# A decoder layer on one core: output projection, routing and experts in one block, and offsets by two-tensor operations

## The chip, the core and the metric

The kernel runs on one core of one Trainium2 chip. The metric is the device time of one execution in microseconds; the time given for a kernel is the median of its runs. The engines are TensorE (PE; PEld its weight loads), VectorE (DVE), ScalarE (ACT), GpSimd (POOL), and SyncE (SP), which issues most DMAs.

## The reference

The input is x of 4 x 1024 tokens with 512 features (D), float32. One layer is two residual parts:

```
x = x + attention(layernorm(x))     # 16 heads, 8 key heads, the top 40% of keys by a routing weight
x = x + experts(layernorm(x))
```

```
def experts(xf):                    # 64 experts, top 6, capacity 128, inner size 352
    scores = softmax(xf @ gate_w.T)
    gate_vals, idx = top_k(scores, 6)
    # each expert takes its first 128 tokens
    h = silu(xe @ w1) * (xe @ w3); ye = h @ w2
    routed = sum over a token's experts of gate * ye
    z = silu(xf @ sw1.T) * (xf @ sw3.T) @ sw2.T      # shared, 2 x 352 inner
    return routed + z
```

The attention ends in `out @ Wo + bo`, with Wo of 512 x 512.

## The kernel before

All large products are taken in pieces: an operand is split into a high part (`copy` to a reduced type, on ACT) and a low part (a subtraction with two tensors, on DVE or POOL), and three matmuls (high x high, low x high, high x low) give one product. Each stage is one block in which every engine runs its own hand-written order of instructions, and semaphores tie them. Stages end with a barrier, after which the semaphores are cleared. There are five functions.

1. `normalise_and_route` (from L127), the first stage: 8 blocks of 512 tokens. Per block DVE takes statistics (L221), ACT the root, DVE the reciprocal (L228) and the offset, minus the mean times the reciprocal (L230), one `scalar_tensor_tensor` on 128 x 4 numbers. ACT then normalises three of the block's four tiles (L268) with scale and offset, and POOL the fourth (L200) from mean and reciprocal, as soon as the reciprocal is there. TensorE turns the tiles (L320), ACT and DVE take high and low parts (L299, L237). POOL also takes the low parts of the weights for queries, keys and values in four blocks (L69, 1024 columns), each after its tile. DVE works through the blocks in order.
2. `project_and_rank` and 3. `attend`, which the change leaves alone.
4. `project_out_and_route` (from L1145): eight halves of 512 tokens (n = 0 to 7), and two steps more that only drain. In step n TensorE projects four tiles of half n (L1434 to L1436), and between them turns the normalised rows of half n-1 (L1454), multiplies them with the gate weights (L1463), turns the order of half n-2 (L1473) and the logits of half n-1 (L1481). POOL adds the bias to x ahead of the projection (L1375), DVE adds the projection (L1290), takes statistics (L1292, L1364), reciprocal (L1298) and offset (L1300), splits the next half's attention (L1285), and ranks half n-2: logits out (L1311), the top eight (L1314), the negated maximum (L1318, a `tensor_scalar`), the hits of the chosen experts (L1322, L1325), the order (L1327), the gates (L1336). ACT takes the root (L1392), the normalised rows (L1397), xt (L1402), exponentials (L1406), logits (L1413) and order (L1418). SP stores x1, rows, xt, gates and orders, and loads the halves.
5. `feed_forward` (from L1487): a sequence of 128 steps, each one expert (64, routed) or one half of the shared inner size for one tile of 128 tokens (32 tiles x 2, shared). The first `BEFORE` = 20 steps are shared, and the other 44 shared ones are spread evenly between the routed ones (R R s R R s R s ...). In step i TensorE does the rise (up-projections, L1877), turns h of step i-1 (L1906), does the fall (down-projection, L1912 to L1914) of step i-2, and turns a gathered expert's rows (L1942). ACT takes high parts and silu (L1821), DVE the low parts of weights (L1672, L1677), h (L1728) and y (L1715). Before step 0, all eight high and low parts of the shared up weights (ACT L1781, DVE L1662) and six of the shared down weights (L1787, L1667) are taken, 704 and 512 columns each. POOL takes the low part of each token tile (L1624), gathers the experts' rows (L1632), and scatters the results with an addition in DRAM (L1639), y for each expert and z for each tile; each scatter waits for the one before. DVE ranks the tokens of all experts in 16 rounds (L1686), one in each of steps 0 to 15, which the first gather needs.

`decoder_layer_kernel` (from L1978) calls the five, and lays out SBUF by hand in `Region`s, but for `feed_forward`, which takes its own tensors after the others are freed.

## Time and profile before

| | |
|---|---|
| median of 3 runs | 1920.04 us (1914.69 to 1923.27) |
| the profiled execution | 1924.22 us, its span 1922.4 us |
| mean granted TensorE clock | 0.971 |
| busy: PE, DVE, ACT, POOL | 93%, 69%, 53%, 45% of the span |
| DMA | 339.68 MB, mean 177 GB/s |
| output projection and routing | from about 875 to 1043 us |
| experts | from about 1060 us to the end |

The page gives one profiled execution; times of rows are from its start. A timeline row is the start, the duration and the instructions run together (x4: four of them), then in brackets how long the engine stood idle before and what released it.

### The profile page before, as it was taken

Reading aid. Unit: us, or ns where it says so; the run is one execution under the profiler, and the core shown is the slowest. Engines: PE = TensorE matmul, PEld = TensorE weight load, DVE = VectorE, ACT = ScalarE, POOL = GpSimd, SP = SyncE. Lnnn points to the kernel's source line nnn. Section 1 sums busy time; section 2 is a strip of 40 time slices with the busy share of each in tenths; the row PEclk is TensorE's granted clock in tenths of the full one; section 3 lists DMA queues with packets and bytes.
Section 4 is the critical chain, followed back from the end, with each engine's and each line's share of the span. In section 5 each row is a group of like instructions: output and inputs, shape, how many; then the busy total and the mean of one; then the engine's idle time right before and its main releaser. Section 6 shows DMA issues by size and latency. Waiting matters only on the chain. (4 is left out here: it accounts for less than half of the span.)

```text
span 1922.4 us, 28024 instructions
## 1 busy us (share of the span) xinstructions
PE 1794.2 (93%) x10057; PEld 1384.3 (72%) x10057; DVE 1333.6 (69%) x2349; ACT 1027.1 (53%) x1909; POOL 867.3 (45%) x790
## 2 busy tenths in 40 slices
PE   5899988999999999998994899999999999999997
PEld 4688865555555555546662899999899999989996
DVE  7699856566566556644985886777777777767774
ACT  5555544555555555553664323665566656555653
POOL 3378777666666666433230123333333434334332
PEclk9899997999999999999997899999999999999998
DMA  6155674343343343226875623889798978988884
GB/s 219 32 177 172 204 220 101 91 96 74 89 102 81 81 99 89 60 68 207 298 259 211 178 44 104 260 240 277 241 271 259 282 241 264 271 253 249 267 255 81
DMA packets 169866, 339.68 MB, mean 177 GB/s; under 512 B 22432, under 2 KB 75424, under 8 KB 160096
## 3 DMA queue, kind: packets, MB, share of 16 engines
q1 hardware_dynamic: 143424, 280.09, 46.0%
q0 software_dynamic: 25600, 57.70, 13.9%
q8 instruction: 81, 1.33, 0.3%
q14 instruction: 57, 0.47, 0.1%
q10 hardware_dynamic: 704, 0.10, 0.0%
HBM read 240.32 MB, written 95.19 MB: 175 GB/s over the span
## 5 line engine op out<-in xcount | busy, mean ns | idle before, releaser
L884 DVE TENSOR_REDUCE c_mx<-c_unit 128x2 f32<-128x832 f32 x256 | 253.0, 1020 | 211.4 <-PE c_unit L1046 210.9
L968 ACT ACTIVATE c_e<-c_ps 128x512 f32<-128x512 f32 x416 | 244.7, 602 | 244.4 <-PE c_ps L1060 217.3
L1672 DVE TENSOR_TENSOR f_w_low<-f_raw,f_w_high 128x704 fp32r<-128x704 f32 x256 | 220.7, 909 | 58.1 <-ACT f_w_high L1801 58.1
L853 POOL TENSOR_TENSOR c_es<-c_e 128x512 f32<-128x512 f32 x128 | 166.9, 1328 | 167.9 <-ACT c_e L968 167.9
L1639 POOL DMA_INDIRECT out<-f_y,f_row_at x64 | 120.3, 1880 | 255.1 <-DMA out<-f_y,f_row_at 124.4
L115 POOL DMA_INDIRECT ahead_rows<-kv_scratch,ahead_rowidx x208 | 198.2, 953 | 58.6 <-issue 55.5
L1801 ACT CAST f_w_high<-f_raw 128x704 fp32r<-128x704 f32 x256 | 185.3, 782 | 55.9 <-PE f_up L1877 55.6
L1821 ACT ACTIVATE f_silu<-f_up 128x352 f32<-128x352 f32 x128 | 59.2, 463 | 204.7 <-PE f_up L1877 204.7
L1877 PE MATMUL f_up<-f_sup_high,f_xs_high 128*128 128x352 f32 x512 | 130.4, 337 | 21.4 <-DVE f_sup_low L1662 16.2
L1677 DVE TENSOR_TENSOR f_w_low<-f_raw,f_w_high 128x512 fp32r<-128x512 f32 (+1 forms) x192 | 132.1, 708 | 22.2 <-ACT f_w_high L1809 22.2
L1639 POOL DMA_INDIRECT out<-f_z,f_token_at x32 | 51.3, 1605 | 189.6 <-DMA out<-f_y,f_row_at 131.3
L1877 PE MATMUL f_up<-f_sup_low,f_xs_high 128*128 128x352 f32 x512 | 126.2, 328 | 0.0
L1877 PE MATMUL f_up<-f_sup_high,f_xs_low 128*128 128x352 f32 x512 | 126.0, 328 | 0.0
L1809 ACT CAST f_w_high<-f_raw 128x512 fp32r<-128x512 f32 (+1 forms) x192 | 114.2, 626 | 21.6 <-PE f_py L1914 20.4
L1877 PE MATMUL f_up<-f_w_high,f_xr_high 128*128 128x352 f32 x512 | 125.6, 326 | 0.0
L1877 PE MATMUL f_up<-f_w_high,f_xr_low 128*128 128x352 f32 x512 | 123.8, 323 | 0.0
L1877 PE MATMUL f_up<-f_w_low,f_xr_high 128*128 128x352 f32 x512 | 123.8, 323 | 0.0
L1728 DVE TENSOR_TENSOR f_h<-f_silu,f_up 128x352 f32<-128x352 f32 x128 | 66.3, 518 | 69.5 <-ACT f_silu L1821 68.2
L1624 POOL TENSOR_TENSOR f_xs_low<-f_xraw,f_xs_high 128x512 fp32r<-128x512 f32 x32 | 46.5, 1454 | 138.0 <-ACT f_xs_high L1793 117.7
L1877 PEld LDWEIGHTS f_up<-f_sup_high,f_xs_high 128*128 128x128 f32 x512 | 89.9, 193 | 24.2 <-issue 22.6
L426 POOL TENSOR_TENSOR b_rot<-b_qkc,b_qks 128x256 f32<-128x256 f32 (+1 forms) x120 | 71.4, 617 | 57.9 <-DVE b_qks L520 55.6
L1079 PE MATMUL c_pout<-c_e,c_v 128*32 128x512 f32 x768 | 97.0, 608 | 0.0
(247 smaller groups left out, 4595.9 us busy)
## 6 DMA issues: line engine op xcount, KB each, us to landing
f_raw<-w SPq DMA_DIRECT2D x64, 1408.0 KB, 6.8
f_raw<-w SPq DMA_DIRECT2D x64, 512.0 KB, 7.4
kv_scratch<-b_kvrow SPq DMA_DIRECT2D x32, 512.0 KB, 3.1
f_raw<-w SPq DMA_DIRECT2D x64, 192.0 KB, 8.8
qh_scratch<-b_qh SPq DMA_DIRECT2D x32, 256.0 KB, 2.7
ql_scratch<-b_ql SPq DMA_DIRECT2D x32, 256.0 KB, 2.3
ahead_q<-qh_scratch SPq DMA_DIRECT2D x32, 256.0 KB, 4.2
c_q<-qh_scratch SPq DMA_DIRECT2D x32, 256.0 KB, 4.4
```

The lines of the kernel that those rows point to most:

```text
L115: nc.gpsimd.indirect_dma_start(self.rows[:, g % 2, n], None, t["kv"][0:(g * 4 // HEADS + 1) * S * KV_HEADS], bass.IndirectOffsetOnAxis(sel ...
L426: engine.tensor_tensor(heads(rot[:, u, cols])[:, :, a:a + DH // 2], heads(qkc[:, u, cols])[:, :, a:a + DH // 2], heads(qks[:, u, cols])[:, ...
L853: nc.gpsimd.tensor_tensor(es[:, u, j], e[:, u, j], e[:, u, 4 + j], ALU.add).then_inc(added, 1)
L884: nc.vector.tensor_reduce(mx[:, h, 2 * m:2 * m + 2, j], unit_of("scores", g, h, p)[:, :, 0:SLOTS], AX_X, ALU.max).then_inc(s1_read, 1)
L968: nc.scalar.activation(e[:, tt % 2, n], ps[at % 2][:], ACT.Exp, scale=SCALE).then_inc(exp_done, 1)
L1079: nc.tensor.matmul(pout[head_rows(j), :], v[:, s, j * FULL + c], e[:, tt % 2, 4 * c + j], start=(c == 0), stop=False)
L1639: nc.gpsimd.indirect_dma_start(t["out"], bass.IndirectOffsetOnAxis(rows[:, what[1]:what[1] + 1], 0), source, None, compute_op=ALU.add).the ...
L1672: nc.vector.tensor_tensor(w13[1][:, at], raw13[:, r % 2, k], w13[0][:, at].bitcast(F32), ALU.subtract).then_inc(w13_low, 1)
L1677: nc.vector.tensor_tensor(w2[1][rows, at], raw2[rows, r % 2, c], w2[0][rows, at].bitcast(F32), ALU.subtract).then_inc(w2_low, 1)
L1801: nc.scalar.copy(w13[0][:, chunk % RING13], raw13[:, r % 2, k]).then_inc(w13_high, 1)
L1809: nc.scalar.copy(w2[0][rows, chunk % RING2], raw2[rows, r % 2, c]).then_inc(w2_high, 1)
L1877: done = nc.tensor.matmul(up[i % 2][:, part, 0:INTER], x, w[:, cols], start=first, stop=last)
```

## The change

- The two functions `project_out_and_route` and `feed_forward` become one block. The first becomes a class, `OutputStage`, that hands each engine its pieces as functions, and `project_out_and_feed_forward` calls them. The order inside output steps 0 to 7 stays. The two draining steps go: their pieces are laid between the first steps of the experts. The barrier and SP's waits for stores between the stages go, and SP waits for all stores after step 9, before the order is loaded.
- TensorE: after the eight output steps, it waits for the last add, then rise 0, turns of half 7's rows, its gate logits, rise 1, turned logits, order of half 6, and so on, as in the diff.
- The shared weights' low parts (`low_sup`, `low_sdown`) move from DVE to POOL. The up weights' high parts are taken by ACT after output steps 4, 5 and 6 (3, 3 and 2 of them) and their low parts by POOL behind the bias of halves 4, 5 and 6. Token tiles 0 and 1 are split ahead of the shared down weights. SP loads the weights and tiles between output steps.
- The sixteen rounds begin at step 5, and 25 shared steps stand ahead of the first routed one (20 before), so that 39 instead of 44 are spread between the routed ones.
- The x1 store is issued when the add is done, ahead of the row store, and no longer after the normalised rows. The identity is not loaded a second time.
- The offset, in the first stage and in the output stage, is two `tensor_tensor` operations (mean x reciprocal, then zero minus that) with a semaphore between, in place of one `scalar_tensor_tensor`. The negated maximum is a `tensor_tensor` (zero minus the maximum) in place of a `tensor_scalar`.
- SBUF for the experts is laid out by hand over what the output stage no longer needs; `raw13` and `y` are two tensors each.

The core of the diff, in the order of the file:

```diff
-                nc.vector.scalar_tensor_tensor(out=offset[:, n % SLOTS], in0=mv[:, n % SLOTS, :, 0], scalar=-1.0, in1=rs[:, n % SLOTS],
-                                               op0=ALU.mult, op1=ALU.mult).then_inc(offset_set, 1)
+                nc.vector.tensor_tensor(shift[:, n % SLOTS], mv[:, n % SLOTS, :, 0], rs[:, n % SLOTS], ALU.mult).then_inc(shifted, 1)
+                dve.wait_ge(shifted, n + 1)
+                nc.vector.tensor_tensor(offset[:, n % SLOTS], zero[:], shift[:, n % SLOTS], ALU.subtract).then_inc(offset_set, 1)
...
+            nc.vector.memset(zero[:], 0.0).then_inc(eps_set, 1)
+            dve.wait_ge(eps_set, 2)
...
@@ the output stage @@
...
                 if 1 <= n <= HALVES:
+                    sp.wait_ge(added, tiles)
+                    sp.dma_start(x1_dram[b1, u1], x[u1][:]).then_inc(x1_stored[u1], 16)
                     sp.wait_ge(normed, tiles)
                     sp.dma_start(row_dram[b1, u1][:, :, 0:D], xrow[:, u1]).then_inc(row_stored[u1], 16)
-                    sp.dma_start(x1_dram[b1, u1], x[u1][:]).then_inc(x1_stored[u1], 16)
...
-                nc.vector.scalar_tensor_tensor(out=offset[:], in0=mv[:, :, 0], scalar=-1.0, in1=rs[:], op0=ALU.mult, op1=ALU.mult).then_inc(offset_set, 1)
-
-            def rank(b, u, n, first):
+                nc.vector.tensor_tensor(shift[:], mv[:, :, 0], rs[:], ALU.mult).then_inc(shifted, 1)
+                dve.wait_ge(shifted, n + 1)
+                nc.vector.tensor_tensor(offset[:], zero[:, 0:4], shift[:], ALU.subtract).then_inc(offset_set, 1)
...
-                nc.vector.tensor_scalar(nmax[:], best[:, :, 0], -1.0, None, ALU.mult).then_inc(nmax_done, 1)
+                nc.vector.tensor_tensor(nmax[:], zero[:, 0:4], best[:, :, 0], ALU.subtract).then_inc(nmax_done, 1)
...
@@ joined function @@
...
-    BEFORE = 20
+    RANK_FROM = 5
+    BEFORE = RANK_FROM + 20
...
+        SUP_OF_STEP = {4: range(0, 3), 5: range(3, 6), 6: range(6, 8)}
...
@@ SP @@
...
+            step, all_stored = out.sync(sp)
+            for n in range(3):
+                step(n)
+            load13(0, t["sw13"][0])
+            step(3)
+            step(4)
+            load13(1, t["sw13"][1])
+            step(5)
+            sp.wait_ge(out.xt_stored[0], 16)
             load_x(0)
-            load13(0, t["sw13"][0])
             load_x(1)
-            load13(1, t["sw13"][1])
-            sp.dma_start(ident[:], t["ident"]).then_inc(consts, 16)
+            step(6)
+            step(7)
+
+            sp.wait_ge(out.projected, TILES)
             load2(0, t["sw2"][0])
             load2(1, t["sw2"][1])
+            step(8)
+            for tile in range(2):
+                sp.wait_ge(xs_low, tile + 1)
+                load_x(tile + 2)
+            step(9)
+            all_stored()
             for half in range(2):
                 sp.dma_start(order[half * EXPERTS:(half + 1) * EXPERTS],
                              t["order"][:, 2 * half:2 * half + 2].rearrange("e b u s -> e (b u s)")).then_inc(order_in, 16)
             sp.dma_start(slot[:], t["slot"]).then_inc(consts, 16)
             sp.dma_start(token_row[:], t["token_row"]).then_inc(consts, 16)
-            for r in range(2):
-                sp.wait_ge(sup_low, KD * (r + 1))
-                load13(r, t["w13"][r])
-                sp.wait_ge(sdown_low, 3 * (r + 1))
-                load2(r, t["w2"][r])
             for i in range(STEPS):
                 tile, after, before = tile_begun(i + 1), routed(i + 1), routed(i - 2)
-                if i == 0:
-                    sp.wait_ge(xs_low, 1)
-                    load_x(2)
-                if tile is not None and tile + 2 < TILES:
+                if i in (6, 12):
+                    r = i // 6 - 1
+                    sp.wait_ge(sup_low, KD * (r + 1))
+                    load13(r, t["w13"][r])
+                    sp.wait_ge(sdown_low, 3 * (r + 1))
+                    load2(r, t["w2"][r])
...
@@ POOL @@
...
+            def low_sup(part, k):
+                pool.wait_ge(sup_high, KD * part + k + 1)
+                nc.gpsimd.tensor_tensor(sup[1][:, part, k], raw13[part][:, k], sup[0][:, part, k].bitcast(F32), ALU.subtract).then_inc(sup_low, 1)
+
+            def low_sdown(part, c):
+                pool.wait_ge(sdown_high, 3 * part + c + 1)
+                rows = chunk_rows(c)
+                nc.gpsimd.tensor_tensor(sdown[1][rows, part, c], raw2[rows, part, c], sdown[0][rows, part, c].bitcast(F32), ALU.subtract).then_inc(sdown_low, 1)
+
+            add_bias = out.gpsimd(pool)
+            for n in range(4):
+                add_bias(n)
+            for n in range(4, 7):
+                add_bias(n)
+                if n == 6:
+                    add_bias(7)
+                for m in SUP_OF_STEP[n]:
+                    low_sup(*divmod(m, KD))
             low_xs(0)
-            pool.wait_ge(padded, 3)
+            low_xs(1)
+            for part in range(2):
+                for c in range(3):
+                    low_sdown(part, c)
...
@@ VectorE @@
...
-                if here:
+                if here and i >= 2:
                     multiply(i)
-                if 1 <= i <= STEPS:
+                if 2 <= i <= STEPS:
                     low_ht(i - 1)
-                if i < ROUNDS:
-                    rank(i)
-                if i == ROUNDS - 1:
+                if i == 2:
+                    gate_rows(HALVES - 1)
+                if RANK_FROM <= i < RANK_FROM + ROUNDS:
+                    rank(i - RANK_FROM)
+                if i == RANK_FROM + ROUNDS - 1:
...
+            out_step, normalise_out, clear_ranked, rank_experts, gate_rows = out.vector(dve)
+            for n in range(HALVES):
+                out_step(n)
             nc.vector.memset(h[:, :, INTER:], 0.0).then_inc(padded, 1)
-            for k in range(KD):
-                low_sup(0, k)
-            for k in range(KD):
-                low_sup(1, k)
-            for c in range(3):
-                low_sdown(0, c)
-            for c in range(3):
-                low_sdown(1, c)
-            dve.wait_ge(consts, 48)
-            nc.vector.tensor_copy(token_at[:], token_row[:]).then_inc(padded, 2)
-            for i in range(STEPS + 3):
+            normalise_out(HALVES - 1)
+            clear_ranked()
+            rank_experts(HALVES - 2)
+            multiply(0)
+            gate_rows(HALVES - 2)
+            multiply(1)
+            low_ht(0)
+            clear_ranked()
+            rank_experts(HALVES - 1)
+            for i in range(2, STEPS + 3):
+                if i == RANK_FROM:
+                    dve.wait_ge(consts, 32)
+                    nc.vector.tensor_copy(token_at[:], token_row[:]).then_inc(padded, 2)
...
@@ ScalarE @@
...
+            out_step, normalise_out, take_xt, exponentials, take_logits, take_order = out.scalar(act)
+            for n in range(4):
+                out_step(n)
+            for n in range(4, 7):
+                out_step(n)
+                for m in SUP_OF_STEP[n]:
+                    high_sup(*divmod(m, KD))
+            act.wait_ge(out.later_low, HALVES - 1)
             high_xs(0)
-            for k in range(KD):
-                high_sup(0, k)
-            for k in range(KD):
-                high_sup(1, k)
+            high_xs(1)
+            out_step(7)
+            normalise_out(HALVES - 1)
+            exponentials(HALVES - 2)
+            take_xt(HALVES - 1)
+            gate(0)
+            take_logits(HALVES - 1)
             for c in range(3):
                 high_sdown(0, c)
+            gate(1)
+            take_order(HALVES - 2)
+            high_ht(0)
             for c in range(3):
                 high_sdown(1, c)
-            for i in range(STEPS + 3):
+            exponentials(HALVES - 1)
+            for i in range(2, STEPS + 3):
...
@@ TensorE @@
...
+            out_step, turn_rows, gate_logits, turn_order, turn_logits = out.tensor(pe)
+            for n in range(HALVES):
+                out_step(n)
+            pe.wait_ge(out.added, TILES)
+            rise(0)
+            turn_rows(HALVES - 1)
+            gate_logits(HALVES - 1)
+            rise(1)
+            turn_logits(HALVES - 1)
+            turn_order(HALVES - 2)
+            turn_h(0)
+            for i in range(2, STEPS + 2):
                 if i < STEPS:
                     rise(i)
-                if 1 <= i <= STEPS:
+                if i == 3:
+                    turn_order(HALVES - 1)
+                if i <= STEPS:
                     turn_h(i - 1)
-                if i == ROUNDS:
+                if i == RANK_FROM + ROUNDS:
                     pe.wait_ge(listed, 2)
                     nc.tensor.transpose(px[:, 0:P], lists[:], ident[:]).then_inc(list_turned, 1)
-                if i >= 2:
-                    fall(i - 2)
+                if i == 2:
+                    pe.wait_ge(out.gate_out, HALVES)
+                fall(i - 2)
```

## Rows read from the trace of the kernel before

**Rows 1.** The page: busy time of each engine; TensorE's granted clock in 40 slices

```profile
PE 1794.2 (93%) x10057; PEld 1384.3 (72%) x10057; DVE 1333.6 (69%) x2349; ACT 1027.1 (53%) x1909; POOL 867.3 (45%) x790
...
PEclk9899997999999999999997899999999999999998
```

**Rows 2.** TensorE's timeline across the seam (start us, us, engine, line, what)

```profile
1020.05 0.60 PE L1481 MATMUL d_pl<-ahead_ident,d_lt 128*128 128x128 f32 x4
...
1042.86 0.69 PE L1473 MATMUL d_pk<-ahead_ident,d_order 128*128 128x128 f32 x2 [7.43 <-DVE d_order L1327]
...
1059.77 0.93 PE L1877 MATMUL f_up<-f_sup_high,f_xs_high 128*128 128x352 f32 x2 [16.22 <-DVE f_sup_low L1662]
...
1082.75 0.49 PE L1877 MATMUL f_up<-f_sup_high,f_xs_high 128*128 128x352 f32 x2
...
1083.08 0.49 PE L1877 MATMUL f_up<-f_sup_low,f_xs_high 128*128 128x352 f32 x2
...
1089.04 0.49 PE L1877 MATMUL f_up<-f_sup_high,f_xs_high 128*128 128x352 f32 x2
```

**Rows 3.** Windows at the seam: us; busy (x) of PE, PEld, DVE, ACT, POOL; PEclk; DMA share; GB/s

```profile
1046.00:1060.00 14.00, 0.23 (x1) 0.26 (x2) 3.41 (x5) 3.50 (x6) 1.26 (x1) 0.50 0.82 299
...
1076.00:1080.00 4.00, 4.00 (x17) 4.00 (x17) 4.00 (x4) 0.00 (x0) 0.00 (x0) 0.60 1.00 371
```

**Rows 4.** Windows of two neighbouring blocks of the first stage

```profile
28.42:34.73 6.31, 5.11 (x30) 3.84 (x29) 5.44 (x15) 5.64 (x10) 2.23 (x2) 1.00 0.48 173
...
34.73:43.10 8.37, 5.10 (x27) 4.03 (x26) 7.50 (x14) 5.94 (x11) 4.46 (x3) 0.91 0.38 131
```

**Rows 5.** Window of the routed phase

```profile
1200.00:1500.00 300.00, 297.30 (x1742) 276.21 (x1742) 224.03 (x361) 179.49 (x326) 110.05 (x72) 1.00 0.86 260
```

**Rows 6.** Timelines of VectorE and POOL in the first stage

```profile
13.58 2.58 POOL L200 TENSOR_SCALAR a_x<-a_x,a_mv,a_rs 128x512 f32<-128x512 f32 x1 [2.73 <-DVE a_rs L228]
...
13.59 0.70 DVE L245 TENSOR_TENSOR a_wrl<-a_wr,a_wrh 128x512 fp32r<-128x512 f32 x1
...
28.42 0.16 DVE L230 SCALAR_TENSOR_TENSOR a_offset<-a_mv,a_rs 128x4 f32<-128x4 f32 x1
...
28.48 2.08 POOL L200 TENSOR_SCALAR a_x<-a_x,a_mv,a_rs 128x512 f32<-128x512 f32 x1 [4.19 <-DVE a_rs L228]
...
34.73 2.28 DVE L230 SCALAR_TENSOR_TENSOR a_offset<-a_mv,a_rs 128x4 f32<-128x4 f32 x1
```

**Rows 7.** Source lines L69 and L1781 (ns min/median/max), then timelines of half 6

```profile
L69 POOL TENSOR_TENSOR qkv_low<-a_qkv_raw,qkv_high x4: 2381/2398/2404, 34.6 to 59.7; 128x1024 fp32r<-128x1024 f32 x4
...
L1781 ACT CAST f_sup_high<-f_raw x8: 772/774/779, 1055.5 to 1062.0; 128x704 fp32r<-128x704 f32 x8
...
982.86 0.48 PE L1434 MATMUL d_po<-wo_high,first_high 128*128 128x512 f32 x1
...
987.67 0.69 DVE L1290 TENSOR_TENSOR first_x<-d_po,first_x 128x512 f32<-128x512 f32 x1 [1.47 <-POOL first_x L1375]
```

**Rows 8.** Source lines L1672 and L1624

```profile
L1672 DVE TENSOR_TENSOR f_w_low<-f_raw,f_w_high x256: 874/884/2072, 1179.0 to 1888.6; 128x704 fp32r<-128x704 f32 x128
...
L1624 POOL TENSOR_TENSOR f_xs_low<-f_xraw,f_xs_high x32: 1262/1305/1896, 1051.2 to 1881.0; 128x512 fp32r<-128x512 f32 x32
```

**Rows 9.** TensorE's timeline: the same place of two steps, three routed and two shared apart

```profile
1273.46 0.49 PE L1906 MATMUL f_ph<-f_ident,f_h 128*128 128x128 f32 x3
...
1306.25 0.49 PE L1906 MATMUL f_ph<-f_ident,f_h 128*128 128x128 f32 x3
```

**Rows 10.** The chain of waits in the routed phase (start us, us, what)

```profile
1282.40 5.32 DMA out<-f_z,f_token_at
...
1288.47 5.47 DMA out<-f_y,f_row_at
...
1294.70 9.52 DMA out<-f_y,f_row_at
...
1315.09 4.92 DMA out<-f_z,f_token_at
```

367 lines of the change are left out of this document (192 added, 175 removed).

## The prediction

> **What bounds the kernel now.** I read the page's head first: TensorE is busy 93% of the span, and the slices of its clock show one deep dent, just behind the middle of the span [rows 1]. So the time is TensorE's, and a change can win where it stands idle or at a low clock, or lose where something makes it wait. The dent is the seam between the two functions to be joined. TensorE's timeline there [rows 2]: projection and routing end with a gap of 7.43 us before the last order, then 16.22 us with nothing, ended by VectorE's low part of a shared weight. In that stretch the granted clock is 0.50, and still 0.60 at 1076 to 1080 [rows 3]: the idle stretch is paid for again by twenty microseconds of slow matmuls. The fourth step of the experts begins at 1082.75, the fifth at 1089.04; that is 6.29 us per shared step at full clock.
>
> Next the two other places that the diff touches. In the first stage TensorE is busy 5.1 of 6.3 to 8.4 us [rows 4] and waits for the normalised tiles, which wait for the offset. In the routed phase TensorE is never idle (297.3 of 300 us) [rows 5], and beside it runs a chain of scatters on POOL's queue, each waiting for the one before.
>
> **Part 1: the offset in the first stage.** One instruction with a scalar and two tensors (L230) becomes two with two tensors, with a semaphore between. Eight blocks. Where POOL is free, L230 takes 0.16 us (28.42); at 34.73 it takes 2.28 [rows 6], and at 34.6 begins the first of POOL's four low parts of 2.40 us (L69) [rows 7]. POOL's own normalise (L200, 2.08 us) is released by the reciprocal and starts at 28.48, 0.06 us behind L230's start: today L230 is just ahead of it. The second new instruction cannot be: it is issued some 0.2 us later. Does a two-tensor instruction wait as L230 does? L1672 is one, with both inputs in SBUF: 884 ns normally, 2072 at most, longer by 1.19, nearly a whole POOL low part (L1624, 1305) [rows 8]. So the second instruction waits for L200: +2.05 us. Is it on the path? The block from 28.42 took 6.31 us, the one from 34.73 took 8.37: the 2.1 us wait in the latter came out whole, with TensorE's work the same in both [rows 4]. So 8 x 2.05 = 16.4, with the extra instruction's 0.1 each in some: **+17**. Bounds: if neither waits, four waits of 2.1 go, but POOL's own tile, 2.07 us after its low part, then ends the block hardly earlier, so -1; if the reciprocal is caught as well, +20. I take the value nearest to L1672's row.
>
> What the row shows is a two-tensor instruction made longer by POOL's length. The Trainium skill, "SBUF — State Buffer", section "Who interferes with whom", says the same of VectorE with two SBUF inputs beside a GpSimd instruction that reads SBUF, and speaks against this change. The skill's "VectorE: DVE Perf Modes", on the two-port mode, keeps that mode to single-source instructions; read alone it would make the new form free of POOL, and the time that of the first rival. No run so far has these 128x4 instructions beside L200.
>
> **Part 2: the join.** Before, from the end of half 6's turned logits (1020.65) to the start of the fifth expert step (1089.04) TensorE needed 68.4 us [rows 2]. After, the same work is laid end to end, with the first up-projections in the gaps: rise of step 0 with a short wait for the last add 4.5, turning half 7's rows 5.3 (16 transposes with their waits for ACT), its gates 4.4, rise of step 1 3.9, small turns 0.8, rise 2 3.9, a turn and fall 0 2.3, rise 3 3.9, order 7 with its waits, a turn and fall 1 4.4. A rise is 24 matmuls, two in 0.33 us (1082.75 to 1083.08), so 3.9, and 2.4 of the 6.29 is the rest of a shared step. The terms for half 7's rows and gates are my estimates from its program: 16 transposes and 8 wide matmuls, with one wait each. Sum 33.4: **-35**. What is late next: the order of half 7 needs VectorE's ranking of it, 7.43 us before, now covered by rises 1 to 3 (11.7 us). Bounds: -30 if the ranking reaches past its cover or the clock slips once, -38 with no waits.
>
> SP: the loads of the shared weights and token tiles now stand between the halves' stores; the x1 store comes earlier, ahead of its rows. VectorE's first add of half 6 waits for POOL's bias (987.67 [rows 7]), which waits for the half's x, so a late x shows at once; but the weight loads are issued after the x loads of their steps, so I cost the queue at nothing. Without that cover each microsecond of a late x would be one of the add. The identity's load goes, priced at nothing, as it was beside others. The negated maximum (L1318) costs the same: one small instruction for another.
>
> **Part 3: low and high parts inside halves 4 to 7.** The eight shared low parts leave VectorE (0.88 us for 704 columns, as L1672 [rows 8]) and go to POOL; from POOL's 2398 ns for 1024 columns I estimate 1.69 us for 704 [rows 7]. They queue ahead of the bias of the next half, and wait for ACT's copies, which come after ACT's whole step. So in steps 5 and 6 the first bias ends at 0.4 + 0.7 + 3 x 1.69 + 1.3 = 7.5 us into the step (0.4 is ACT's last copy of the step before; a bias has the size of L1624 and its 1.3 us). Before, step 6 began at 982.86 and its first add at 987.67, 4.8 in: 2.7 late, twice, 5.4. ACT's three copies (0.77 each, with some overlap 2.1) stand ahead of the root on which rows and gates rest, in three steps: 6.3 [rows 7]. And POOL, idle before, is busy 13.5 us more, just where VectorE has two-tensor instructions: the hits (L1322), the split (L1285), the gates (L1336). How long those wait no row shows: at least nothing, at most one low part each for eight parts, 13.5. L1672's row says that such waits happen, its median that most miss; half, 7. Sum **+19**, from +5 (late biases alone) to +25.
>
> **Part 4: the routed phase.** 25 shared steps instead of 20 come before the first routed one, so 39 instead of 44 lie between. TensorE's work is the same, but the scatters (64 of y, with less of z between) must fit in less of it: 64 x 6.73 + 39 x 6.29 = 676 us instead of 708. Now TensorE takes 32.79 us for three routed and two shared steps (1273.46 to 1306.25), and the chain 32.69 for its three y and one z (1282.40 to 1315.09) [rows 9, 10]: no slack that I can see. With issue a z link is 6.1 (to 1288.47) and a y link (26.6 for three) 8.87. The new pattern of five routed and three shared has 5 x 8.87 + 1.5 x 6.1 = 53.5 us of chain and 5 x 6.73 + 3 x 6.29 = 52.5 of TensorE; 1.0 x 12.8 patterns = 13, of which I keep half, since the links take up slack with their length: **+7**. A link's transfer takes 5.47 or 9.52 us [rows 10] with what else the DMA engines carry (busy 0.86 now [rows 5], 0.86 x 708/676 = 0.90 then), so from 0 (more short ones when pressed) to +20 (fewer short ones, last rival).
>
> **Sum.** 17 - 35 + 19 + 7 = +8. The profiled execution took 1924.2 (span 1922.4 and 1.8 around it), 4.2 above the median of 1920.0. 1924.2 + 8 = 1932, and 1920 + 8 = **1928** as median: no change that can be told, since a measurement of this kernel tells some 0.5%, 9.6 us.
>
> **Rivals.**
> - The two-tensor form does not wait for POOL, as the change would have it. Then part 1 is 0 and four waits of 2.1 go, of which at most 1 us shows: 1928 - 17 = 1911. For it: L245, of two tensors, ran in 0.70 us from 13.59, inside POOL's instruction of 13.58, and it was that one which grew, to 2.58 from 2.08 [rows 6]; against it L1672. 0.13.
> - VectorE's instructions in halves 4 to 7 slip between POOL's and the late bias is caught up by the next add: part 3 is +5: 1928 - 14 = 1914. For it: TensorE has two output banks and is seldom short in these steps. 0.15. With the first: 1897, 0.07.
> - The slower side: the scatter chain decides. From the point at which five y and one and a half z links exceed TensorE's 52.5 us, the excess comes back through the two y buffers as idle TensorE. A short y link is 6.2 us with its issue, a long one 10.2, and one in three is short [rows 10]. If one in four is, the mean is 9.2, the chain 5 x 9.2 + 9.2 = 55.2, and 2.7 x 12.8 = 35; with the slack that I took in part 4 (half) 17 to 20 in place of 7: 1928 + 13 = 1941. For it: chain and TensorE tie today, and DMA is at 0.86 [rows 5]. Against: TensorE stood idle for 2.7 us of 300 only. 0.25.
> - The forecast: 0.40.
>
> **Numbers.** 1928 has its own spread of 1919 to 1937: part 2 by 4 either way, part 3 by 6, part 1 by 3, not all on one side. The range 1904 to 1945 takes in 1911, 1914 and 1941 with part of their spread, and leaves the double case and the ends, under 0.2. Faster than 1910.4: the double case and most of the lower half of the first two, 0.20. Slower than 1929.6: the chain's 0.25 less a little, and a third of the forecast's own, 0.38. Between: 0.42.
>
> **What would show it.** Part 1: each of eight instructions for the offset in the first stage at about 2 us in its second half, blocks of 8.4 and 10.4 us instead of 6.31 and 8.37; wrong if both stay at 0.16. Part 2: no idle TensorE over 3 us between half 7 and step 4, clock 1.00 there. Part 3: the first add of halves 5 and 6 at 7.5 us into their steps, released by POOL, and steps of 21 to 25 us instead of 18.9 (982.86 to 1020.65 is two of them). Part 4: TensorE's waits for VectorE's h or for y behind scatters, some 7 us in all, and patterns of 53 us. The forecast is wrong if the first stage is no longer than before, or if steps 4 to 7 keep their 18.9 us.

## The result and the profile after the change

The change made the kernel 0.6% slower: 1927.36 us in the median of five runs (1919.72 to 1931.1) against 1914.69 for the kernel before on the same chip (1912.86 to 1923.27), a ratio of 1.0061 with a 95% interval of 1.0038 to 1.0085. The forecast was 1928, in a range of 1904 to 1945. It was made as 8 us over a median of 1920; the measured difference is 11.7 us (0.61% of 1914.7), with 7 to 16 inside the interval. The profiled execution after took 1925.6 us with a span of 1923.8, so it lies near its median. That of before (1924.2) lies 9.5 above its own median of five, which must be kept in mind when the two traces are subtracted. A ratio compares the means of two kernels; executions in the chip's slower state, over 1.5% longer than a kernel's fastest, are left out of it, though not out of the medians given below.

The page of the kernel after, to be read beside [rows 1]: TensorE is busy for 7.5 us more with the same 10057 matmuls, and of the 40 slices of its clock (48 us each) the 21st and 22nd, 962 to 1058 us, stand at 8 tenths. Before, it was the 22nd and 23rd, at 7 and 8. The 21st lies inside the output projection, where the clock had been full.

```profile
PE 1801.7 (94%) x10057; PEld 1389.5 (72%) x10057; DVE 1341.0 (70%) x2352; ACT 1030.3 (54%) x1911; POOL 871.5 (45%) x804
...
PEclk8899997999999999999988999999999999999998
```

I cut both traces at the same four places of TensorE's program: the first matmul of the output projection, the end of half 6's turned logits, the start of expert step 4 (counting from 0), and TensorE's last matmul. The first stage ends where the next one's first matmul begins. Worked out from the timelines; the first two columns are times from the span's start, the others lengths, all in us:

| profiled execution | stage 1 ends | projection begins | eight halves | seam, to step 4 | step 4 to last matmul |
|---|---|---|---|---|---|
| before | 75.9 | 875.4 | 145.2 | 68.4 | 820.8 |
| after | 77.6 | 874.7 | 167.6 | 35.2 | 833.9 |
| after, second chip | 75.6 | 868.4 | 165.4 | 35.1 | 831.9 |

So the parts are +1.7, +22.4, -33.2 and +13.1 us, 4.0 in sum; the untouched attention stages between took 2.4 less, and the span differs by 1.4. Four other kernels with the old seam, of the experiments below, show it 63.3, 64.2, 64.5 and 65.2 us long: the profiled execution of before had a slow seam by some 4 us. (Their eight halves, where they have the old offset, took 144.7, 144.9 and 145.5, beside 145.2 here, so that a difference of 2 us there can be told for the old order.) Against those the join gained 29, and the sum is +8, inside the measured 7 to 16.

TensorE's timeline of the kernel after across the seam, to be read beside [rows 2]:

```profile
1042.49 0.59 PE L1961 MATMUL f_up<-f_sup_high,f_xs_high 128*128 128x352 f32 x2 [0.20 <-DVE d_x L1287]
...
1047.56 1.09 PE L1464 MATMUL f_up<-ahead_ident,d_xrow 128*128 128x128 f32 x8 [1.00 <-ACT d_xrow L1395]
...
1074.06 0.44 PE L1481 MATMUL f_py<-ahead_ident,d_order 128*128 128x128 f32 x2 [0.36 <-DVE d_order L1327]
...
1077.50 0.49 PE L1961 MATMUL f_up<-f_sup_high,f_xs_high 128*128 128x352 f32 x2
```

The first rise waits 0.20 us where it waited 16.22, and the order of half 7 waits 0.36 where it waited 7.43. Step 4 begins 35.2 us after the logits; 33.4 was the sum. The clock was not at its full level all through: the window around half 7's gate logits (columns as in [rows 3]) shows 0.66, behind two short waits for ScalarE of 1.0 and 2.1 us.

```profile
1050.00:1060.00 10.00, 9.23 (x26) 4.68 (x27) 3.31 (x11) 5.63 (x11) 0.33 (x1) 0.66 0.91 349
```

VectorE and POOL in the first stage of the kernel after, beside [rows 6]:

```profile
29.00 0.16 DVE L232 TENSOR_TENSOR a_shift<-a_mv,a_rs 128x4 f32<-128x4 f32 x1
29.20 0.16 DVE L234 TENSOR_TENSOR a_offset<-a_zero,a_shift 128x4 f32<-128x4 f32 x1
...
35.51 2.28 DVE L232 TENSOR_TENSOR a_shift<-a_mv,a_rs 128x4 f32<-128x4 f32 x1
37.82 0.20 DVE L234 TENSOR_TENSOR a_offset<-a_zero,a_shift 128x4 f32<-128x4 f32 x1
```

```profile
29.07 2.09 POOL L202 TENSOR_SCALAR a_x<-a_x,a_mv,a_rs 128x512 f32<-128x512 f32 x1 [4.38 <-DVE a_rs L230]
35.37 2.40 POOL L69 TENSOR_TENSOR qkv_low<-a_qkv_raw,qkv_high 128x1024 fp32r<-128x1024 f32 x1 [4.21 <-ACT qkv_high L64]
37.76 2.08 POOL L202 TENSOR_SCALAR a_x<-a_x,a_mv,a_rs 128x512 f32<-128x512 f32 x1
```

The second instruction (29.20) ran in 0.16 us in the middle of POOL's normalise (29.07 to 31.16), against the first term of the sum. The first instruction (35.51) waits for POOL's low part as the old instruction did. Over all profiles of this study the first stage ends at 75.6 to 77.6 us with the new form, and at 74.0 to 75.9 with the old: 1.6 us between the means.

The eight halves in one window each, first before and then after:

```profile
875.40:1020.60 145.20, 138.32 (x592) 96.02 (x592) 114.57 (x301) 80.60 (x143) 42.23 (x32) 0.98 0.80 274
```

```profile
874.70:1042.30 167.60, 146.06 (x592) 100.71 (x592) 130.19 (x308) 87.54 (x154) 58.07 (x42) 0.93 0.76 257
```

The same 592 matmuls kept TensorE busy for 7.7 us more, because the granted clock, a mean of its two levels (1.2 and 2.4 GHz), fell from 0.98 to 0.93 of the higher one: about a third of the 22.4 us is slower matmuls, and the other 14.7 are waits. The lower clock stands where TensorE also stood idle: from 1000 to 1010 us it was busy for 7.01 of 10 at a clock of 0.66, from 1020 to 1030 for 6.22 at 0.81. Its waits for ScalarE's normalised rows grew from 3.2 to 11.2 us, and it waited 6.6 us for VectorE's adds, which it had not done before.

VectorE's gates, and what POOL did beside them, all of the kernel after:

```profile
924.94 4.84 DVE L1337 SCALAR_TENSOR_TENSOR d_gates<-d_ex,d_itot,d_mask 128x64 f32<-128x64 f32 x4
...
969.76 5.21 DVE L1337 SCALAR_TENSOR_TENSOR d_gates<-d_ex,d_itot,d_mask 128x64 f32<-128x64 f32 x4
974.89 0.68 DVE L1287 TENSOR_TENSOR first_x<-f_up,first_x 128x512 f32<-128x512 f32 x1
...
1015.29 4.84 DVE L1337 SCALAR_TENSOR_TENSOR d_gates<-d_ex,d_itot,d_mask 128x64 f32<-128x64 f32 x4
```

```profile
924.57 5.12 POOL L1373 TENSOR_TENSOR d_x<-d_x,d_wide 128x512 f32<-128x512 f32 x4 [13.39 <-DMA d_x<-x]
...
954.33 5.00 POOL L1373 TENSOR_TENSOR first_x<-first_x,d_wide 128x512 f32<-128x512 f32 x4 [24.63 <-DMA first_x<-x]
969.83 5.06 POOL L1702 TENSOR_TENSOR f_sup_low<-f_raw,f_sup_high 128x704 fp32r<-128x704 f32 x3 [10.50 <-ACT f_sup_high L1848]
...
1015.00 5.05 POOL L1373 TENSOR_TENSOR d_x<-d_x,d_wide 128x512 f32<-128x512 f32 x4 [10.14 <-DMA d_x<-x]
```

Four gate instructions took 0.87 us in each of the eight halves before, and take 4.84, 5.21 and 4.84 in three of them now. Only the middle group (969.76) meets the low parts: it takes as long as the three that run beside it, which take 5.06, the 1.69 each of the estimate. The add behind it (974.89), which frees TensorE's output bank, is 4.3 us late. The other two groups meet POOL's bias, which reads two tensors as well and which the kernel before had too. There the bias of half 3 began 3.2 us behind the gates (929.13 against 926.00). Now its x is loaded 7 us earlier, measured from the first matmul of the projection (914.79 instead of 922.69), since the x1 store ahead of it no longer waits for the normalised rows, and its bias begins just as the gates do (924.57 against 924.94). So a store issued earlier cost four microseconds of VectorE; no run undoes that edit by itself.

The third row to see is 954.33: POOL stood idle 24.63 us for the x of half 4, which was late. Its load stands in SP's queue (kernel after) behind a weight load of 1.4 MB and an x1 store:

```profile
931.60 0.59 SPq L1609 DMA_DIRECT2D f_raw<-sw  x1
...
934.00 0.61 SPq L1242 DMA_DIRECT2D out<-first_x  x1
...
945.74 0.37 SPq L1219 DMA_DIRECT2D first_x<-x  x1
```

11.7 us lie between the x1 store and the load that waits for it. They were 8.2 in the kernel before, where no weight load stood ahead (for half 5, ahead of which none stands in either kernel, they were 9.8 and are 12.1, so the weights are not all of it):

```profile
933.85 0.51 SPq L1248 DMA_DIRECT2D out<-first_x  x1
...
942.03 0.37 SPq L1225 DMA_DIRECT2D first_x<-x  x1
```

In the routed phase, windows from 1200 to 1850 us, first of the kernel before and then of the kernel after (columns as in [rows 5]):

```profile
1200.00:1850.00 650.00, 644.88 (x3765) 599.28 (x3764) 483.50 (x779) 387.61 (x703) 242.43 (x156) 1.00 0.86 260
```

```profile
1200.00:1850.00 650.00, 636.59 (x3703) 591.50 (x3702) 487.56 (x784) 389.06 (x703) 221.41 (x153) 0.99 0.86 260
```

TensorE did 62 matmuls fewer in the same 650 us, which is some 11 us of work at the pace of before. And what TensorE (from 1090 us) and VectorE's y waited for, kernel after (us in total, times, longest):

```profile
PE f_py L1996 <- issue: 9.7, 4, 2.9
PE f_up L1961 <- POOL f_xs_low L1670: 5.5, 4, 1.9
```

```profile
DVE f_y L1775 <- DMA out<-f_y,f_row_at: 17.6, 4, 4.9
```

TensorE waits four times for y's output bank, which VectorE empties only when the scatter of two experts before has landed. That wait did not exist before. The one for token tiles' low parts did (5.1 us, twice). Its longest now, 1.92 us at 1092.20 (step 6, token tile 3), comes from POOL's queue. The tile's low part stands there behind the first scatter of z, and POOL stood idle 16.42 us for that scatter's token numbers, which SP loads only after the orders (1080.99):

```profile
1089.13 1.63 POOL L1687 DMA_INDIRECT out<-f_z,f_token_at  x1 [16.42 <-DVE f_token_at L1840]
1090.21 1.84 POOL L1670 TENSOR_TENSOR f_xs_low<-f_xraw,f_xs_high 128x512 fp32r<-128x512 f32 x1
```

What the prediction named as signs: VectorE's first add came 8.9 us into the step of half 5 and 7.3 into that of half 6 (7.5 forecast), but POOL released only the second. Steps 4, 5 and 6 took 21.9, 24.3 and 23.8 us, inside the 21 to 25. Step 3 took 21.0 where it had taken 18.5; no term of the sum lay there, but the gates that met the bias do.

### The profile page after: what moved, and what is told of

Its sections match the earlier page's. It is cut to its first block, busy times and chain, and to the rows that moved or that the text cites. A ratio compares the mean times of both kernels' runs of the same rounds, so it can differ in the third digit from the quotient of the medians.

```text
span 1923.8 us, 28030 instructions
## 1 busy us (share of the span) xinstructions
PE 1801.7 (94%) x10057; PEld 1389.5 (72%) x10057; DVE 1341.0 (70%) x2352; ACT 1030.3 (54%) x1911; POOL 871.5 (45%) x804
## 4 chain that ended last, share of the span: by engine, by line
DMA 26%; PE 17%; DVE 4%; issue 3%; POOL 1%; ACT 1%; SPq 0%; POOLq 0%; DVEq 0%; ACTq 0%
DMA out<-f_y,f_row_at 19%; PE f_up L1961 9%; DMA out<-f_z,f_token_at 6%; PE f_pz L1996 1%; PE f_pz L1998 1%; PE f_pz L1997 1%; PE f_pz L1472 1%; DVE d_gates L1337 1%; PE f_ph L1990 1%; PE f_up L1450 1%; DMA out<-first_x 1%; PE f_up L1451 1%; PE f_up L1452 1%; DVE d_al L1282 1%; POOL out L1687 0%
## 5 line engine op out<-in xcount | busy, mean ns | idle before, releaser
L889 DVE TENSOR_REDUCE c_mx<-c_unit 128x2 f32<-128x832 f32 x256 | 253.0, 1020 | 212.5 <-PE c_unit L1051 212.1
L1732 DVE TENSOR_TENSOR f_w_low<-f_raw,f_w_high 128x704 fp32r<-128x704 f32 x256 | 227.0, 936 | 60.9 <-ACT f_w_high L1868 60.9
L1687 POOL DMA_INDIRECT out<-f_y,f_row_at x64 | 107.9, 1686 | 324.4 <-DMA out<-f_y,f_row_at 177.6
L1876 ACT CAST f_w_high<-f_raw 128x512 fp32r<-128x512 f32 (+1 forms) x192 | 115.4, 628 | 26.1 <-PE f_py L1998 23.8
L1961 PEld LDWEIGHTS f_up<-f_w_high,f_xr_high 128*128 128x128 f32 x512 | 89.1, 189 | 3.4
```

Of the source, the lines that this page charges most:

```text
L889: nc.vector.tensor_reduce(mx[:, h, 2 * m:2 * m + 2, j], unit_of("scores", g, h, p)[:, :, 0:SLOTS], AX_X, ALU.max).then_inc(s1_read, 1)
L1687: nc.gpsimd.indirect_dma_start(t["out"], bass.IndirectOffsetOnAxis(rows[:, what[1]:what[1] + 1], 0), source, None, compute_op=ALU.add).the ...
L1732: nc.vector.tensor_tensor(w13[1][:, at], raw13[r % 2][:, k], w13[0][:, at].bitcast(F32), ALU.subtract).then_inc(w13_low, 1)
L1876: nc.scalar.copy(w2[0][rows, chunk % RING2], raw2[rows, r % 2, c]).then_inc(w2_high, 1)
L1961: done = nc.tensor.matmul(up[i % 2][:, part, 0:INTER], x, w[:, cols], start=first, stop=last)
```

## The experiments

All ratios are against the kernel before, run between on the same chip, in five rounds, with 95% intervals; e_ports is a single execution of another program. Of the change's variants only e_both_old2 and e_next_old ran beside the change unaltered (e_again). The others are set against it by their ratios, from other chips, and by the length of the eight halves in one profile each; two profiles of the change differ in it by 2 us (167.6, 165.4).

**The new forms alone (e_forms).** The kernel before, and only these lines changed in both stages, and the negated maximum:

```diff
-nc.vector.scalar_tensor_tensor(out=offset[:], in0=mv[:, :, 0], scalar=-1.0, in1=rs[:], op0=ALU.mult, op1=ALU.mult)
+nc.vector.tensor_tensor(shift[:], mv[:, :, 0], rs[:], ALU.mult).then_inc(shifted, 1)
+dve.wait_ge(shifted, n + 1)
+nc.vector.tensor_tensor(offset[:], zero[:, 0:4], shift[:], ALU.subtract)
```

> The kernel before with the new forms alone: offsets of both stages and the negated maximum by two-tensor operations. Theory A (the profile after: the second instruction took 0.16 us beside POOL's one-tensor normalise): blocks of the first stage longer by 0.2 us each, so +1 to +2 us in all. Rival B (the prediction's part 1): the second instruction waits for POOL's normalise, +17 us. Rival C (the forms win something elsewhere, as in the output stage): faster by 2 us or more.

Measured: 1.0039 (1.0023 to 1.0054), 7.5 us slower. The first stage is as theory A has it, 0.8 us longer (76.65 against 75.87), but the total fits none of the three, since the eight halves took 150.5 us against 145.2. The tile of the offset there, of e_forms and of the kernel before (ns min/median/max):

```profile
L1308 DVE TENSOR_TENSOR d_offset<-d_zero,d_shift x8: 163/1212/1224, 892.2 to 1028.2; 128x4 f32<-128x4 f32 x8
```

```profile
L1300 DVE SCALAR_TENSOR_TENSOR d_offset<-d_mv,d_rs x8: 161/162/1299, 893.1 to 1022.5; 128x4 f32<-128x4 f32 x8
```

The mechanism of the prediction's part 1 is real, but in the other stage: the second instruction, 0.2 us later than the old one, meets POOL's bias, which has two tensors, and takes 1.2 us in six of the eight halves; the first one takes 1.1 and 1.3 in two. TensorE's waits for ACT's normalised rows grew with it, from 3.2 to 8.3 us within the halves, which is about what these lost. In the change's own profile three of the eight second instructions take 1.2 to 1.6 us, beside a bias or a low part.

**VectorE beside POOL, measured by itself (e_ports).** No layer is computed. Eight VectorE instructions of one kind, each waiting for the one before, start with a row of five POOL instructions of 128x512:

```diff
+if p == "pointers": op = nc.gpsimd.tensor_scalar(pool_out[:], pool_a[:], pool_b[:, 0:1], pool_b[:, 1:2], ALU.subtract, ALU.mult)
+elif p == "immediate": op = nc.gpsimd.tensor_scalar(pool_out[:], pool_a[:], 2.0, None, ALU.mult)
+else: op = nc.gpsimd.tensor_tensor(pool_out[:], pool_a[:], pool_b[:], ALU.subtract)
```

> No layer is computed: eight VectorE instructions of each of five kinds (two tensors 128x4, scalar and two tensors 128x4, reciprocal 128x4, two tensors 128x512, statistics of one tensor 128x512), each kind beside POOL doing nothing, POOL's one tensor with two pointers (the normalise), one tensor with an immediate, and two tensors, all 128x512. Theory A (from the profile after): two-tensor instructions of VectorE wait only beside POOL's two-tensor ones, up to 1.3 us each; beside POOL's one-tensor ones they take their idle time, and it is POOL's that may grow. Rival B (the prediction's reading): they wait beside every POOL instruction that reads SBUF, up to 2.1 us. Reciprocal and statistics wait in neither.

VectorE's timeline; in order, beside an idle POOL (from 3.34), one tensor with pointers (21.29), one tensor with an immediate (77.82), two tensors (118.60):

```profile
3.34 1.54 DVE L2100 TENSOR_TENSOR m_four_out<-m_four_a,m_four_b 128x4 f32<-128x4 f32 x8 [0.29 <-POOL m_spare L2119]
...
9.06 5.78 DVE L2106 TENSOR_TENSOR m_big_out<-m_big_a,m_big_b 128x512 f32<-128x512 f32 x8 [0.32 <-POOL m_spare L2119]
...
21.29 1.96 DVE L2100 TENSOR_TENSOR m_four_out<-m_four_a,m_four_b 128x4 f32<-128x4 f32 x8 [0.32 <-POOL m_spare L2119]
...
77.82 2.40 DVE L2100 TENSOR_TENSOR m_four_out<-m_four_a,m_four_b 128x4 f32<-128x4 f32 x8 [5.22 <-POOL m_spare L2119]
...
118.60 5.49 DVE L2100 TENSOR_TENSOR m_four_out<-m_four_a,m_four_b 128x4 f32<-128x4 f32 x8 [2.22 <-POOL m_spare L2119]
125.48 5.48 DVE L2102 SCALAR_TENSOR_TENSOR m_four_out<-m_four_a,m_four_b 128x4 f32<-128x4 f32 x8 [1.39 <-POOL m_spare L2119]
132.35 1.67 DVE L2104 RECIPROCAL m_four_out<-m_four_a 128x4 f32<-128x4 f32 x8 [1.39 <-POOL m_spare L2119]
139.21 10.64 DVE L2106 TENSOR_TENSOR m_big_out<-m_big_a,m_big_b 128x512 f32<-128x512 f32 x8 [5.19 <-POOL m_spare L2119]
```

Eight small two-tensor instructions take 1.54 us alone, 1.96 to 2.40 beside POOL's one-tensor ones, and 5.49 beside its two-tensor ones. The form with a scalar waits just as much (5.48). In both, every other one of the eight takes 1.1 to 1.3 us, nearly one POOL instruction, and the ones between 0.16. Reciprocal takes 1.67 in all four cases, and statistics 5.80. Theory A holds but for 0.2 to 0.9 us in eight small instructions and 1.3 in eight wide ones. The Trainium skill, "SBUF — State Buffer", section "Who interferes with whom", says that a VectorE instruction with two SBUF inputs contends with a GpSimd instruction that reads SBUF. Here only the two-tensor ones of POOL hold it for long, so the measurement decides; and `scalar_tensor_tensor` and `tensor_tensor` stand alike, so the new form frees nothing.

**25 shared steps ahead (e_before25).** The kernel before with one number changed:

```diff
-    BEFORE = 20
+    BEFORE = 25
```

> The kernel before with 25 instead of 20 shared steps ahead of the first expert, and nothing else. Theory A (scatter chain, part 4): 5 to 10 us slower, with TensorE waiting 2 to 3 us at a time for the output bank of y, and VectorE's y for the scatter of two experts before. Rival B (what the routed phase lost after the change comes from the new layout or from what the join leaves late): no change, within 2 us, and no such waits. Rival C (the first gather no longer waits for anything, the later start is free): faster by 1 to 3 us.

Measured: 1.0051 (1.0032 to 1.0069), 10 us slower, theory A at its upper end. A wait of TensorE's that the kernel before did not have, and the window from 1200 to 1850:

```profile
PE f_py L1912 <- issue: 7.2, 3, 3.1
```

```profile
1200.00:1850.00 650.00, 640.49 (x3716) 593.50 (x3715) 487.61 (x787) 390.88 (x707) 229.47 (x154) 0.99 0.86 260
```

**The same without the scatters of z (e_noz).** On 25 steps ahead. The shared experts' result stays out of the output, and with its scatters goes the wait of its copy for them:

```diff
-links = [... for what in ((ROUTED, routed(i)), (TILE_PART, tile_ended(i))) if what[1] is not None]
+links = [... for what in ((ROUTED, routed(i)),) if what[1] is not None]
-                if ended is not None:
-                    scatter((TILE_PART, ended), z_done, token_at, z[:, ended % 2])
```

> The kernel before with 25 shared steps ahead, and without the scatters of z (the shared experts' results stay out of the output). The chain of scatters has 64 links instead of 96. Theory A (the chain's length as a whole makes TensorE wait): the waits for y's bank go, links have slack, about 10 us faster than with them, and some 5 more from the last scatter that is not there: near 0.995 of before. Rival B (one y scatter beside DMA traffic is too slow for the two buffers, whatever the chain holds besides): waits of TensorE stay, only the last 5 us go: near 1.002.

Measured: 0.999 (0.9939 to 1.0041) on a chip with more scatter in its runs. That is some 12 us under the ratio of e_before25, where 15 were expected; the interval holds the 0.995 of theory A and the 1.002 of rival B, so the time alone does not decide. The window does: TensorE is busy 650.00 of 650 us and waits for nothing. From 1200 us on POOL's scatters wait 209.5 us for VectorE's y (18.5 in e_before25), and 47.0 for each other, where it was 363.

```profile
1200.00:1850.00 650.00, 650.00 (x3807) 604.05 (x3806) 493.75 (x809) 401.48 (x726) 218.62 (x139) 1.00 0.84 261
```

```profile
POOL out L1639 <- DVE f_y L1713: 209.5, 32, 20.5
```

**A third buffer for y (e_y3).** On 25 steps ahead:

```diff
-        y = sb("f_y", [P, 2, D])
+        y = sb("f_y", [P, 3, D])
-                    dve.wait_ge(scattered, 16 * (link_of[ROUTED, r - 2] + 1))
+                    dve.wait_ge(scattered, 16 * (link_of[ROUTED, r - 3] + 1))
```

> The kernel before with 25 shared steps ahead of the first expert (10 us slower than before) and three buffers for y instead of two. Theory A (the chain of scatters is too long as a whole, buffers only put the wait off): 0 to 3 us faster than with two, the last scatters later behind TensorE's last matmul. Rival B (the chain is long enough only for some experts, and a third buffer bridges them): the waits of TensorE for the output bank go, 5 to 9 us faster, near 1917.

Measured: 1.0096 (1.0059 to 1.0132) on another chip, not faster than the 1.0051 with two, so both theories miss. The waits for the bank went, and others came, in POOL's queue: the chain falls further behind (a y lay ready for 9.1 us in the mean before its scatter began, 7.7 with two buffers), and what is queued behind its scatters, token tiles' low parts and gathers, comes later. TensorE's waits of e_y3 from 1200 us:

```profile
PE f_up L1877 <- POOL f_xs_low L1624: 12.2, 4, 3.2
PE f_px L1942 <- DMA f_scratch<-xrow_scratch,f_row_at: 6.3, 4, 3.5
```

The step from 25 steps with two buffers to three is from one chip to another, so its size is not known well. That the chain as a whole is too long, as theory A has it, fits both this and e_noz; that two buffers were better because they held its backlog small is my reading.

**Low parts behind all biases (e_lowlast).** On the kernel after:

```diff
-            for n in range(4, 7):
-                add_bias(n)
-                if n == 6:
-                    add_bias(7)
+            for n in range(4, 8):
+                add_bias(n)
+            for n in range(4, 7):
                 for m in SUP_OF_STEP[n]:
                     low_sup(*divmod(m, KD))
```

> The kernel after the change, but POOL does all biases (halves 0 to 7) ahead of the eight shared low parts. Theory A (late biases and the gates that meet POOL's train in halves 4 and 6 cost the most): halves 4 to 6 shorter by 3 to 5 us each, 10 to 14 us faster than after, near 1915. Rival B (the late x, behind weight loads and x1 stores in SP's queue, costs the most): 2 to 4 us faster only, POOL's bias still released by the x load. Rival C (the low parts, late now, delay the first up-projection): 0 or slower.

Measured: 1.0007 (0.9988 to 1.0025), 1917.8 us, close to theory A in the total. But the eight halves took 161.5 us, only 4 to 6 less than the 165.4 and 167.6 of the change, half of what A said or less. The gates were not freed: in three halves they still took 2.96, 4.02 and 4.78 us instead of 0.87, each time beside a bias.

**Weight loads behind the x loads (e_loads), and both (e_both).**

```diff
-            load13(0, t["sw13"][0])
-            step(3)
+            step(3, lambda: load13(0, t["sw13"][0]))
```

and likewise the second weight load behind the x load of step 5, the token tiles behind that of step 6.

> The kernel after the change, but the first two weight loads and the two token tiles are issued behind the x load of an output step instead of ahead of the step. Theory A (the x of halves 4 and 6 is late because its load and the x1 store ahead of it share the DMA engines with 1.4 MB of weights): x loads issued 3 us earlier, halves 3 and 5 shorter, 3 to 6 us faster than after (near 1923). Rival B (the low parts on POOL alone make the halves long): 0 to 1 us.

> Both edits: POOL does all biases ahead of the low parts, and the loads go behind the x loads. Low parts last gave 1917.8, 9.5 us under the median of after. Theory A (two separate causes): another 3 to 6 us, near 1913. Rival B (both edits take away the same wait, since a late x and a late bias end in the same add): no faster than low parts last alone.

Measured: 1.0014 (0.998 to 1.0047) and 1.0018 (0.9989 to 1.0047). The eight halves took 162.1 and 161.3 us. In the halves each edit alone gives back 3 to 6 us, as theory A of e_loads has it, and both together no more: rival B of e_both. A likely reason, not shown by itself: an add needs bias and x, and the one hides behind the other, and behind both lie ACT's copies and VectorE's gates, which neither edit frees (2.95, 4.78 and 5.19 us in three halves of e_both, the first two beside a bias).

**And the old offset (e_both_old, e_both_old2).** The two edits, with `scalar_tensor_tensor` again for the offset in both stages.

> As the one before, with the offsets by one scalar_tensor_tensor again. Theory A (in the output stage the second two-tensor instruction meets POOL's bias, 1.2 us a half, as in the kernel with the forms alone, which was 7.5 us slower): 3 to 7 us faster than with the new forms. Rival B (in the joined kernel the biases come at another time than the offset, whose median is 0.16 us in the profile after): within 2 us.

> Biases first, loads behind the x loads, offsets by one instruction, once more, beside the unaltered change. Theory A (late x and biases, gates beside POOL's train and the second offset instruction are what the halves lost): 12 to 20 us faster than the change unaltered, 0.2 to 0.6% faster than before. Rival B (its first result was the chip's scatter): within 5 us of the change.

Measured: 0.9966 (0.994 to 0.9992) on one chip, beside 1.0018 for e_both there: 10 us, more than theory A's 3 to 7. On another chip it was 1.0025 (0.9962 to 1.0088), beside 1.0072 (1.0019 to 1.0125) for the change unaltered. These 9 us lie between the 12 to 20 of theory A and the 5 of rival B, and the two intervals overlap. The halves took 154.0 us in the first profile, 7 under e_both, with the clock at 0.97 where e_both had 0.94. The second profile shows 160.3, but is of an execution of 1936.7 us, too far above the others' 1910.2 to be compared. With the 7.5 us of e_forms, the one-instruction offset is worth some 5 to 10 us; that this version beats the kernel before is not shown, since the second interval reaches past 1.

**The change once more (e_again) and low parts in threes (e_next_old).**

> The kernel after the change once more, unaltered, as the base for the others of this set. It was 0.61% slower than before (0.38 to 0.85); the same is expected here, +7 to +16 us.

> As the one before, but POOL takes the low parts in threes behind the bias of the next half (halves 5, 6, 7), not all behind the last. Theory A (POOL's two-tensor train costs by what VectorE does beside it, and 13.5 us of it in half 7 meets hits, gates and offset): half 7 shorter by 2 to 4 us, halves 5 and 6 longer by less than 1 each: 1 to 3 us faster. Rival B (each low part makes one VectorE instruction wait wherever it is): the same, within 1 us.

```diff
-            for n in range(4, 8):
-                add_bias(n)
+            add_bias(4)
             for n in range(4, 7):
+                add_bias(n + 1)
                 for m in SUP_OF_STEP[n]:
                     low_sup(*divmod(m, KD))
```

The change came out at 1.0072, inside what was expected. e_next_old gave 1.0017 (0.9977 to 1.0057), with halves of 158.1 us, 4 more than e_both_old: it can't be told from e_both_old2 in time, so where the train is best put stays open.

## Why the prediction was right or wrong, point by point

- **Part 1, the offset in the first stage, +17: wrong.** The step that failed is "so the second instruction waits for L200". L1672's longest execution had met a POOL instruction of two tensors (L1624, at 1653.72), and L200 has one. Measured: 1.6 to 1.7 us in the first stage. The row that spoke for an offset that does not wait, L245 beside L200 [rows 6], was there and was given to a rival with a chance of 0.13. The mechanism struck where the prediction had not priced it, at the bias in the output stage: the forms alone cost 7.5 us, of which 5.3 in the eight halves.
- **Part 2, the join, -35: right in kind, nearly in size.** TensorE's 35.2 us stand against 33.4 in the sum, and no wait is over 3 us. The gain is 33.2 us between the two profiles, but about 29 against the seam of four sibling kernels, just under the least that the prediction allowed (30): it had taken a slow seam for the usual one. The clock, forecast at 1.00, fell to 0.66 for some 10 us.
- **SP's queue, 0: wrong.** It was costed at nothing because weight loads stand behind the x loads of their steps. They stand ahead of the next step's x1 store, on which the next x load waits, and share the DMA engines with it. Putting them behind gave back 3 to 6 us of the halves. The earlier x1 store, also taken as free, brought a bias onto the gates of VectorE.
- **Part 3, the halves, +19: the size is right (20 to 22), its composition not.** The terms that it had, late biases, copies ahead of the root and waits beside POOL's train, were each a loss of its own at full clock. But 7.7 of the 22.4 us are slower matmuls at a granted clock of 0.93, a cost that the prediction charged to the old seam and to nothing here. Some 5 us come with the offset and 3 to 6 with late x, which the terms did not have either; these shares overlap, and in the joined kernel part of each is the clock again (TensorE was busy for 143.5 us in the halves of e_loads and for 141.1 in those of e_both_old). Of the three groups of gates that grew from 0.87 us, one met POOL's train (5.21), as predicted, and two met biases (4.84 each). What ACT's copies cost was not measured by itself: VectorE's waits for the root grew from 3.7 us to 5.2 only, with one of 2.6, where 6.3 had been counted.
- **Part 4, the routed phase, +7: right mechanism, too small.** One number, 20 to 25, cost 10 us (6 to 13), and step 4 to the last matmul grew by 11 to 13. Of it 1.92 us are the wait for token tile 3, behind POOL's first scatter. The term was 13 by its own sum and was halved for slack that the links did not have.
- **The total** lies on the forecast by luck, because errors cancelled: 15 too much in the first stage, against 3 too little in the halves (the offset's 5 are in them), 6 in the routed phase, and 6 that the join gained less (29 for 35). Of the rivals, "the two-tensor form does not wait" held for the first stage, and the slower one, the chain of scatters, held in part: the chain decides, at a little over half of the 20 us that it was given.

## What to carry to other kernels

Ask of each POOL instruction whether it reads two tensors before giving it a VectorE partner with two: it is the pair that waits, and a small instruction then takes the time of the large one. An instruction split in two is later by its own issue, and can fall into a neighbour's window that the single one just missed. When work is drawn ahead of a phase, count what runs beside it at a fixed length: a serial chain of DMAs needs its time, and a third buffer only moved where it was felt here. A wait on TensorE can be paid for twice, once as the wait and once as slower matmuls: compare its busy time for the same matmuls, not the gaps alone.

## What the runs showed of the hardware

Eight dependent 128x4 instructions with two tensors took 1.54 us alone and 5.49 beside five POOL instructions of two tensors, whose own train did not grow (6.63 us, as beside reciprocals). Beside POOL's one-tensor ones they took 1.96 to 2.40. Eight wide two-tensor ones went from 5.78 to 7.06 beside POOL's form with pointers and to 10.64 beside its two-tensor one, and there POOL's five grew too, from 10.77 to 12.18 and from 6.63 to 7.93. Reciprocal and statistics took the same time whatever POOL did.

The granted clock fell inside a stage that is busy on the whole: the eight halves with 6.9 us of idle TensorE ran at 0.98, with 21.5 us at 0.93, and the same 592 matmuls took 138.3 and 146.1 us.
